# A transformer block on eight cores: who stacks the operands of head 0, who copies the second key stack, and in which step each quad is projected

## The chip, the cores and the metric
One Trainium2 chip, 8 cores, one program on all of them, no traffic between cores. The metric is the time on the device of the slowest core, in microseconds (us); the kernel before took 185.05 us (median of 3 runs).

## What is computed
The reference is a "macaron" block on x of 2 x 1024 x 128, float32:
```python
x = x + 0.5 * ffn(layernorm(x))
x = x + attention(layernorm(x))     # 16 heads of 64, rotary, causal
x = x + 0.5 * ffn(layernorm(x))
# ffn: xr, xk mix x with the token before it
#      sigmoid(xr Wr^T) * (square(relu(xk Wk^T)) Wv^T)
```
Some weights are scaled up (wq and wk by 5, their biases by 8), so the softmax needs its row maxima and the scores need near-float32 precision.

## The kernel before, in words
Four cores share a batch. Each core runs the first ffn and the second layer norm over all 1024 tokens of its batch (8 tiles of 128, in two halves, and a small halo group), and attention and the last ffn for its own 264 query columns (8 blocks of 33).

**Precision.** TensorE multiplies in a rounded float32 format. So operands are split in a head (rounded by ScalarE) and a rest (value minus head, by GpSimd or VectorE). A projection is three matmuls: head by head, head by rest, rest by head (L902). For the scores the parts are stacked in rows: KS holds a head's key heads in rows 0 to 63 and its key rests in rows 64 to 127, QS holds the query heads twice, so one matmul gives head by head plus rest by head ("first scores", L916). KB holds the key heads again and rows of ones, QB the query rests and the negated row maxima, so the "second scores" (L937) add head by rest and shift the scores by the maximum. KS and KB are rings of 5 heads, QS and QB of 8.

**Units.** Four heads are a quad (QUADS = 4). A quad has three units: u = 0 the queries (264 columns), 1 and 2 the two halves of the keys (512 columns). A unit is two fills of a PSUM bank by TensorE (`project`), four products with the rotary tables by VectorE (L681), two sums and two rests by GpSimd (`rotate`, L441, L445) and two roundings by ScalarE (L534) between them. For the unit QUICK_UNIT VectorE does sums and rests itself (L692, L696). SyncE then moves the rows of each head by DMA from parts_k into KS (L350) and KB (L353); queries go out to DRAM (L322) and back into QS and QB (L331 to L333).

**Order.** Every engine has its own hand-written queue, joined by semaphores; each runs strictly in its order. In front of the heads: first ffn, second layer norm (norm scales on GpSimd, L386, L389; normalization on VectorE, L601; GpSimd first prepares the value weights, L406 to L412, after the load of bv), the products of value and output weights (L872), the transposes (L816), the splitting of the tokens (L516, L517, L661, L663), then six units (FIRST_UNITS, quads 0 and 1). Then the first scores of head 0, its column maximum (begun by ScalarE, L543, seven steps by VectorE, L710), transposes (L953), a reduction (L715), the rows back (L959) and the shift row (L727).

Then 16 steps. Step h on TensorE: second scores of h; a fill, if a unit is due in this step (UNIT_AT: quad 2 in steps 1 to 3, quad 3 in steps 5 to 7); weighing of the tokens for head h-1, part 0 (L974); first scores of h+1, part 2; the other fill; weighing, part 1; first scores of h+2, part 0; transposes for the maximum of h+1; weighing, part 2; max rows; first scores of h+2, part 1; project_out of h-2 (L991). ScalarE in step h: three exponentials (L552), begin_max(h + 2), the rounding of the unit of step h-1, and the copy of the weighted tokens of head h-1 (L559), which waits until TensorE has weighed them. VectorE: add_output(h-3) (L742), products, maxima. At the end comes the last ffn.

TensorE's second scores wait for KB's DMAs and the shift row:
```python
pe.wait_ge(kb_loaded[slot], 16 * 2 * (h // K_RING + 1))
pe.wait_ge(aux_ready, h + 1)
```

## Time and profile before
| what | us |
|---|---|
| median of 3 runs (lowest, highest) | 185.05 (184.89, 188.21) |
| profiled execution, its own time | 184.38 |
| its span, slowest core (core 5) | 182.6 |
| spans of the other cores | 179.2 to 182.3 |
| PE (TensorE matmul) busy | 147.0 (81%) |
| DVE (VectorE) busy | 124.5 (68%) |
| POOL (GpSimd) busy | 67.7 (37%) |
| ACT (ScalarE) busy | 61.8 (34%) |

The span runs from the first to the last instruction of the core. L numbers are lines of the kernel before. SPq is the queue of SyncE, which only issues DMAs here; the time of an issue is in the chain under SPq, its flight under DMA. "[... <-X]" is how long an engine was idle before the group and who ended that.

### The profile page before, as it was taken

What the parts mean: (1) busy time and instruction counts of PE and PEld (TensorE: products, weight loads), DVE (VectorE), ACT (ScalarE), POOL (GpSimd) and SP (SyncE); (2) the same over time, 40 slices, a digit from 0 to 9 for tenths busy, and PEclk for the clock granted to TensorE, in tenths of its full rate; (3) what the DMA queues carried; (4) which work ended last, traced back from release to release, by engine and by line L of the source; (5) the groups of instructions that cost most, each with busy time, mean ns of one, the idle gap of its engine ahead of it and who ended that gap; (6) DMA issues with size and microseconds to landing.
All of it is one profiled execution on the core that took longest, in us unless ns stands there. A gap on an engine that the chain in (4) does not pass through costs nothing.

```text
span 182.6 us, 3009 instructions; the slowest of 8 cores (179.2 to 182.6 us)
## 1 busy us (share of the span) xinstructions
PE 147.0 (81%) x1000; PEld 127.5 (70%) x1000; DVE 124.5 (68%) x347; ACT 61.8 (34%) x139; POOL 67.7 (37%) x82
## 2 busy tenths in 40 slices
PE   0269976128727678999999999999999999999891
PEld 0144766017516476987999999999999999998561
DVE  1978825676999387477796989896676766744432
ACT  3045315110331345312534533446334233334011
POOL 3630199232966826430749530848300000000100
PEclk9999999655895555599999999999999999999999
DMA  4999920000359995569976699957698700000001
GB/s 129 241 175 230 357 84 7 0 0 0 76 132 248 220 215 126 151 150 247 240 180 178 153 264 221 208 146 178 139 203 180 172 2 4 0 0 4 0 0 30
DMA packets 12834, 24.15 MB, mean 132 GB/s; under 512 B 2728, under 2 KB 8979, under 8 KB 12435
## 3 DMA queue, kind: packets, MB, share of 16 engines
q1 hardware_dynamic: 12819, 23.96, 54.8%
q8 instruction: 8, 0.13, 0.3%
q14 instruction: 7, 0.06, 0.1%
HBM read 8.93 MB, written 2.43 MB: 62 GB/s over the span
## 4 chain that ended last, share of the span: by engine, by line
PE 50%; DMA 14%; SPq 14%; DVE 8%; POOL 6%; issue 4%; ACT 1%; DVEq 0%
PE PS L974 18%; DMA bv<-in_bv 8%; PE PS L991 7%; SPq L350 6%; PE PS L937 6%; PE PS L916 6%; PE PS L902 4%; DMA KS<-parts_k 3%; PE PS L953 3%; SPq L353 3%; DVE rt L681 2%; DMA q_scratch<-parts_q 2%; PE PS L822 2%; POOL parts_k L408 2%; DVE rt L692 2%
## 5 line engine op out<-in xcount | busy, mean ns | idle before, releaser
L974 PE MATMUL PS<-early,XN 128*128 128x264 f32 (+7 forms) x256 | 46.4, 316 | 0.0
L710 DVE TENSOR_TENSOR early<-PS,early 128x231 f32<-128x231 f32 (+6 forms) x112 | 32.8, 293 | 13.3 <-PE PS L926 7.8
L974 PEld LDWEIGHTS PS<-early,XN 128*128 128x128 f32 x256 | 38.0, 193 | 2.0
L441 POOL TENSOR_TENSOR rt<-rt 128x512 f32<-128x512 f32 (+1 forms) x22 | 23.4, 1083 | 21.0 <-DVE rt L681 21.0
L916 PE MATMUL PS<-QS,KS 128*128 128x264 f32 (+7 forms) x128 | 28.7, 330 | 1.1 <-DMA KS<-parts_k 1.1
L552 ACT ACTIVATE early<-PS 128x496 f32<-128x496 f32 (+1 forms) x48 | 21.0, 503 | 16.5 <-PE PS L937 16.5
L916 PEld LDWEIGHTS PS<-QS,KS 128*128 128x128 f32 x128 | 22.1, 215 | 2.3 <-issue 1.4
L681 DVE SCALAR_TENSOR_TENSOR rt<-PS,b_all,rope_k 128x512 f32<-128x512 f32 x32 | 22.2, 743 | 2.0 <-PE PS L902 1.8
L902 PE MATMUL PS<-xs,ws 128*128 128x512 f32 x48 | 17.6, 504 | 5.1 <-DVE rt L681 5.1
L445 POOL TENSOR_TENSOR parts_k<-rt,parts_k 128x512 f32<-128x512 f32 x14 | 18.0, 1306 | 7.7 <-ACT parts_k L534 7.7
L543 ACT ACTIVATE early<-PS 128x264 f32<-128x264 f32 x16 | 6.3, 392 | 39.6 <-PE PS L926 39.6
L937 PE MATMUL PS<-QB,KB 96*128 96x264 f32 (+7 forms) x128 | 18.7, 291 | 0.2 <-DVE QB L727 0.2
L816 PE MATMUL PS<-ident,XN 128*128 128x128 f32 (+2 forms) x18 | 4.5, 382 | 17.5 <-DVE XN L601 17.5
L937 PEld LDWEIGHTS PS<-QB,KB 96*128 96x128 f32 x128 | 17.3, 208 | 0.4 <-issue 0.3
L902 PEld LDWEIGHTS PS<-xs,ws 128*128 128x128 f32 x48 | 10.9, 248 | 7.7 <-DVE rt L681 5.7
L460 POOL TENSOR_TENSOR var_eps<-mv,eps 88x3 f32<-88x3 f32 x1 | 0.2, 188 | 43.1 <-DVE mv L788 43.1
L816 PEld LDWEIGHTS PS<-ident,XN 128*128 128x128 f32 (+2 forms) x18 | 2.9, 194 | 18.4 <-DVE XN L601 12.2
L715 DVE TENSOR_REDUCE neg_max<-PS 88x3 f32<-88x384 f32 x16 | 8.8, 553 | 8.8 <-PE PS L953 8.8
L991 PE MATMUL PS<-VO,Y 128*88 128x130 f32 x96 | 14.0, 282 | 0.8 <-ACT Y L559 0.5
L742 DVE SCALAR_TENSOR_TENSOR XQ<-PS,recip,XQ 88x128 f32<-88x128 f32 x48 | 13.8, 341 | 1.0 <-POOL XQ L456 0.5
L601 DVE TENSOR_SCALAR XN<-X,mv,rstd 128x128 f32<-128x128 f32 (+2 forms) x18 | 9.6, 684 | 7.2 <-POOL rstd L389 6.9
L991 PEld LDWEIGHTS PS<-VO,Y 128*88 128x88 f32 x96 | 10.9, 158 | 1.2 <-issue 0.6
(103 smaller groups left out, 202.5 us busy)
## 6 DMA issues: line engine op xcount, KB each, us to landing
KS<-parts_k SPq DMA_DIRECT2D x64, 128.0 KB, 3.1
KB<-parts_k SPq DMA_DIRECT2D x32, 128.0 KB, 2.8
q_scratch<-parts_q SPq DMA_DIRECT2D x16, 132.0 KB, 2.5
QS<-q_scratch SPq DMA_DIRECT2D x8, 264.0 KB, 4.4
rope_k<-in_rope_k SPq DMA_DIRECT2D x1, 2048.0 KB, 19.5
QB<-q_scratch SPq DMA_DIRECT2D x4, 264.0 KB, 5.0
rt<-in_w SPq DMA_DIRECT2D x1, 1024.0 KB, 6.0
rope_q<-in_rope_q SPq DMA_DIRECT2D x1, 528.0 KB, 15.4
```

What stands on the lines that cost most here:

```text
L350: sp.dma_start(KS[HALF * a:HALF * (a + 1), slot, :].bitcast(F32), parts_k[rows, g % 2, a, :]).then_inc(k_loaded[slot], 16)
L441: pool.tensor_tensor(place[:, 2 * half, :], place[:, 2 * half, :], place[:, 3 - 2 * half, :], ALU.add).then_inc(sums_ready, 1)
L445: pool.tensor_tensor(unit_parts(g, u, 2 + half), place[:, 2 * half, :], unit_parts(g, u, half), ALU.subtract).then_inc(part_rests_ready, 1)
L552: act.activation(PT[:, h % 2, PART_START[part]:PART_START[part] + n], PS[:, bank_of(h, part), 0:n], ACT.Exp).then_inc(exps_ready, 1)
L681: dve.scalar_tensor_tensor(out=rt[:, n % 2, 2 * half + k, cols], in0=PS[:, fill_bank(fill), cols], scalar=b_all[:, g, what:what + 1], in1= ...
L710: dve.tensor_tensor(place, PS[:, bank_of(h, part), start:start + cols_of(b)], place, ALU.max).then_inc(max_steps, 1)
L742: dve.scalar_tensor_tensor(out=XQ[:, t, :], in0=bank[:, t, 0:E], scalar=recip[:, h % 2, t:t + 1], in1=XQ[:, t, :], op0=ALU.mult, op1=ALU.a ...
L902: done = pe.matmul(place, weights[:, a, :], tokens[:, b, :], start=(n == 0), stop=(n == 2))
L916: pe.matmul(bank[:, start:start + cols_of(b) + extra(b)], KS[:, slot, b * P:(b + 1) * P], QS[:, h % Q_RING, b * PITCH - extra(b):], start= ...
L937: done = pe.matmul(bank[:, start:start + cols_of(b) + extra(b)], KB[:, slot, b * P:(b + 1) * P], QB[:, h % Q_RING, b * PITCH - extra(b):], ...
L974: done = pe.matmul(PS[:, Y_BANK, b * PITCH:NQ], XN[:, b, :], PT[:, h % 2, col:col + cols_of(b)], start=(b == 0), stop=(b == PARTS[2][-1][0]))
L991: done = pe.matmul(PS[0:QT, out_bank(h), t * OUT_PITCH:(t + 1) * OUT_PITCH], Y[:, h % 2, t * QT:(t + 1) * QT], VO[:, h, :], start=True, st ...
```

## The change
- The order of units is SEQUENCE, with the queries as u = 1 and the key halves as 0 and 2: only quad 0 and the query unit of quad 1 come in front of the heads; the other eight units run in steps 0, 1, 2, 3, 4, 6, 7 and 8.
- Head 0 is stacked by the engines: ScalarE writes its rounded parts, and GpSimd and VectorE its rests, straight into QS, KS and QB, with no DMA. The DMAs of queries and keys begin with head 1.
- For two units of quad 0 (SUMMED_UNITS) TensorE adds the products, by matmuls with the identity into PSUM; ScalarE rounds from there and VectorE takes the rests.
- KB's key heads are copied from KS by ScalarE, one copy of 64 x 1024 for each head, in place of two DMAs; the ones are 3 rows, loaded once by a DMA from a constant that GpSimd sets. The second scores contract 67 rows instead of 96. The memsets of QB and KB go.
- GpSimd takes the weight rests ahead of the norm scales, and the value weights in four pieces, each pair behind a normalization. ScalarE rounds the weights behind two relus. The value products (now two quads ahead of head 0's scores and two behind) and the transposes are in another order, with 16 dummy matmuls between. Tables are loaded in the order of use, x1 is stored first.
- VectorE leaves the halved ffn values in PSUM (the addition reads them there). In ScalarE's steps 1 and 2 the rounding comes ahead of begin_max; head 1's first scores come behind head 0's second scores.

```diff
-AUX = 32
+AUX = DK
 OUT_PITCH = E + 2
 UNITS = 3
-UNIT_Q = 0
-FIRST_BANKS = (MAX_BANK, PROJ_BANK, Y_BANK)
-FIRST_UNITS = [(g, u) for g in range(2) for u in range(UNITS)]
+UNIT_Q = 1
+FIRST_BANKS = (MAX_BANK, PROJ_BANK, Y_BANK, MAX_BANK, PROJ_BANK, MAX_BANK, PROJ_BANK, Y_BANK)
+SEQUENCE = [(0, 0), (0, UNIT_Q), (0, 2)] + [(g, u) for g in range(1, QUADS) for u in (UNIT_Q, 0, 2)]
+FIRST_UNITS = SEQUENCE[:4]
 FIRST_FILLS = 2 * len(FIRST_UNITS)
-QUICK_UNIT = (0, 2)
-UNIT_AT = {QUAD * g - 7 + u: (g, u) for g in range(2, QUADS) for u in range(UNITS)}
+SUMMED_UNITS = [(0, UNIT_Q), (0, 2)]
+SUM_BANKS = ((0, 1), (3, 4))
+VO_BANKS = (3, 4, 3, 4)
+UNIT_AT = dict(zip((0, 1, 2, 3, 4, 6, 7, 8), SEQUENCE[4:]))
...
+        def products_place(n):
+            return parts_k[:, 0, :, CHUNK:S] if n == 0 else rt[:, (n + 1) % 2, :, :]
...
+            sp.dma_start(wv, wv_in).then_inc(value_weights_loaded, 16)
             sp.dma_start(bv[:, :], bv_in).then_inc(value_weights_loaded, 16)
-            sp.dma_start(rope_q[:, :, :], rope_q_in).then_inc(tables_loaded, 16)
-            sp.dma_start(rope_k[:, :, :], rope_k_in).then_inc(tables_loaded, 16)
+            sp.dma_start(b_all[:, :, :], b_in).then_inc(biases_loaded, 16)
+            sp.dma_start(rope_k[:, :, 0:CHUNK], rope_k_in[:, :, 0:CHUNK]).then_inc(key_table_loaded[0], 16)
+            sp.dma_start(rope_q[:, :, :], rope_q_in).then_inc(query_table_loaded, 16)
+            sp.dma_start(rope_k[:, :, CHUNK:S], rope_k_in[:, :, CHUNK:S]).then_inc(key_table_loaded[1], 16)
+            sp.dma_start(wo, wo_in).then_inc(output_weights_loaded, 16)
             sp.dma_start(mask[:, :], mask_in).then_inc(mask_loaded, 16)
             sp.dma_start(tile_of[:, :], tiles_in).then_inc(mask_loaded, 16)
             sp.dma_start(first[:, :], first_in).then_inc(mask_loaded, 16)
             sp.dma_start(bo[:, :], bo_in).then_inc(mask_loaded, 16)
+            sp.wait_ge(keys_ones_set, 1)
+            sp.dma_start(KB[DK:DK + QTILES, :, :].bitcast(F32), ones[:, :].unsqueeze(1).to_broadcast([QTILES, K_RING, S])
+                         ).then_inc(ones_loaded, 16)
...
+                    if h == 1 and a == 0:
+                        sp.wait_ge(pe_heads_ready, 4)
+                    elif h == 1 and a == 2:
+                        sp.wait_ge(part_rests_ready, 2 * pool_units(0, 0))
+                        sp.wait_ge(pe_rests_ready, 3)
+                    elif h == 1 and a == 3:
+                        sp.wait_ge(pe_rests_ready, 4)
+                    elif h and h % QUAD == 0 and a == 0:
+                        sp.wait_ge(part_heads_ready, pool_heads(g, UNITS - 1, 1))
                     elif h % QUAD == 0 and a == 2:
                         sp.wait_ge(part_rests_ready, 2 * pool_units(g, UNITS - 1))
                     sp.dma_start(KS[HALF * a:HALF * (a + 1), slot, :].bitcast(F32),
                                  parts_k[rows, g % 2, a, :]).then_inc(k_loaded[slot], 16)
-                for a in range(2):
-                    sp.dma_start(KB[AUX + HALF * a:AUX + HALF * (a + 1), slot, :].bitcast(F32),
-                                 parts_k[rows, g % 2, a, :]).then_inc(kb_loaded[slot], 16)
+            def keep_queries_tokens():
...
+            keep_queries_tokens()
+            sp.wait_ge(pe_rests_ready, 2)
+            for h in range(1, QUAD):
+                store_query(0, h)
+            sp.wait_ge(q_stored, q_stores(1))
+            load_queries(0, 1)
             for g in range(QUADS):
-                stack_queries(g)
+                if g:
+                    stack_queries(g)
                 for h in range(QUAD * g, QUAD * (g + 1)):
-                    stack_keys(h)
-                if g == 0:
...
+                    if h:
+                        stack_keys(h)
...
-            pool.memset(QB[0:AUX, :, :].bitcast(F32), 0.0).then_inc(aux_set, 1)
...
+            for g in range(QUADS):
+                weight_rests(g)
             norm_scale(1, 0, GROUP_TILES[0], rows_of(1, GROUP_TILES[0][0]))
             norm_scale(1, 1, GROUP_TILES[1], rows_of(1, GROUP_TILES[1][0]))
-            weight_rests(1)
-            weight_rests(2)
+            pool.wait_ge(normalized, 5)
+            pool.wait_ge(value_weights_loaded, 32)
+            pool.tensor_copy(wv_first[:, :], wv[:, :, 0]).then_inc(value_weights_ready, 1)
+            pool.wait_ge(value_weights_ready, 1)
+            value_weights(0)
+            value_weights(1)
             norm_scale(1, 2, GROUP_TILES[2], rows_of(1, GROUP_TILES[2][0]))
-            weight_rests(3)
+            pool.wait_ge(normalized, 6)
+            value_weights(2)
+            value_weights(3)
+            pool.wait_ge(value_weights_ready, 1 + QUADS)
+            pool.tensor_copy(wv[:, :, 0], bv[:, :]).then_inc(value_weights_ready, 1)
...
+                if (g, u) == (0, 0):
+                    pool.wait_ge(sums_ready, 2)
+                    for half in range(2):
+                        pool.wait_ge(part_heads_ready, pool_heads(g, u, half))
+                        pool.tensor_tensor(KS[DK + HALF * half:DK + HALF * (half + 1), 0, 0:CHUNK],
+                                           place[0:HALF, 2 * half, :], unit_parts(g, u, half)[0:HALF, :],
+                                           ALU.subtract).then_inc(first_key_rests, 1)
+                        pool.wait_ge(first_key_rests, half + 1)
...
+            def round_first_keys():
+                for half in range(2):
+                    act.activation(KS[HALF * half:HALF * (half + 1), 0, 0:CHUNK],
+                                   products_place(0)[0:HALF, 2 * half, :], ACT.Copy).then_inc(first_head_rounded, 1)
+            def round_summed(k):
+                (g, u), cols = SUMMED_UNITS[k], slice(0, unit_cols(SUMMED_UNITS[k][1]))
+                for half in range(2):
+                    act.wait_ge(pe_sums_ready, 2 * k + half + 1)
+                    act.activation(unit_parts(g, u, half).bitcast(F32R), PS[:, SUM_BANKS[k][half], cols],
+                                   ACT.Copy).then_inc(pe_heads_ready, 1)
+                for half in range(2):
+                    rows, heads = slice(HALF * half, HALF * (half + 1)), unit_parts(g, u, half)[0:HALF, :]
+                    act.wait_ge(pe_heads_ready, 2 * k + half + 1)
+                    if u == UNIT_Q:
+                        for place in (QS[rows, 0, :], QS[DK + HALF * half:DK + HALF * (half + 1), 0, :]):
+                            act.activation(place, heads, ACT.Copy).then_inc(first_head_rounded, 1)
                     else:
-                        act.wait_ge(sums_ready, 2 * pool_units(g, u) - 1 + half)
-                    act.activation(unit_parts(g, u, half).bitcast(F32R), rt[:, n % 2, 2 * half, cols],
-                                   ACT.Copy).then_inc(part_heads_ready, 1)
+                        act.activation(KS[rows, 0, CHUNK:S], heads, ACT.Copy).then_inc(first_head_rounded, 1)
+            def copy_key_heads(h):
+                if h == 0:
+                    act.wait_ge(first_head_rounded, 8)
+                else:
+                    act.wait_ge(k_loaded[h % K_RING], k_loads(h))
+                if h >= K_RING:
+                    act.wait_ge(shifted, score_no(h - K_RING, 3))
+                act.activation(KB[0:DK, h % K_RING, :], KS[0:DK, h % K_RING, :], ACT.Copy).then_inc(kb_copied, 1)
...
+            copy_vo(0)
+            round_unit(0, 0)
+            round_summed(0)
+            copy_vo(1)
+            round_first_keys()
+            act.wait_ge(part_rests_ready, 2)
+            act.wait_ge(first_head_rounded, 6)
+            round_summed(1)
+            copy_key_heads(0)
+            act.activation(warm[:, :], eps[0:1, 0:1], ACT.Exp)
             begin_max(0)
-            round_unit(*FIRST_UNITS[-2])
-            begin_max(1)
+            copy_vo(2)
+            copy_vo(3)
             for h in range(H):
                 exponentials(h)
+                if h == 0:
+                    begin_max(1)
+                    copy_key_heads(1)
+                if h in (1, 2):
+                    round_unit(*UNIT_AT[h - 1])
                 if h + 2 < H:
                     begin_max(h + 2)
                 if h == 0:
                     round_unit(*FIRST_UNITS[-1])
-                if h - 1 in UNIT_AT:
+                if h > 2 and h - 1 in UNIT_AT:
                     round_unit(*UNIT_AT[h - 1])
                 if h:
                     copy_weighted(h - 1)
+                    if h + 1 < H:
+                        copy_key_heads(h + 1)
...
-            dve.memset(KB[0:AUX, :, :].bitcast(F32), 1.0).then_inc(keys_ones_set, 1)
...
-                dve.tensor_tensor(X[rows, places, :], X[rows, places, :], XN[rows, places, :],
+                dve.tensor_tensor(X[rows, places, :], values, X[rows, places, :],
...
+            split_tokens(0)
+            split_tokens(1)
+            normalize(1, 2, *group(1, 2), X, XN)
+            products(0, 0, 0)
+            split_tokens(2)
+            products(0, 0, 1)
+            products(0, UNIT_Q, 0)
+            products(0, UNIT_Q, 1)
+            products(0, 2, 0)
+            split_summed(0)
+            products(0, 2, 1)
+            split_first_head(0)
+            split_first_head(1)
+            split_summed(1)
...
+                pe.wait_ge(kb_copied, h + 1)
...
+            def begin_sums(k):
+                (g, u), cols = SUMMED_UNITS[k], slice(0, unit_cols(SUMMED_UNITS[k][1]))
+                n = unit_no(g, u)
+                if k == 1:
+                    pe.wait_ge(vo_ready, 2)
+                for a in range(2):
+                    pe.wait_ge(products_ready, 4 * n + 1 + a)
+                    pe.matmul(PS[:, SUM_BANKS[k][a], cols], ident[:, :], products_place(n)[:, a, cols],
+                              start=True, stop=False)
+            def end_sums(k):
+                (g, u), cols = SUMMED_UNITS[k], slice(0, unit_cols(SUMMED_UNITS[k][1]))
+                n = unit_no(g, u)
+                for a in range(2):
+                    pe.wait_ge(products_ready, 4 * n + 3 + a)
+                    pe.matmul(PS[:, SUM_BANKS[k][a], cols], ident[:, :], products_place(n)[:, 3 - a, cols],
+                              start=False, stop=True).then_inc(pe_sums_ready, 1)
...
+            transpose_group(1, 0)
+            transpose_group(1, 1)
+            keep_busy(9, 3)
+            project(0, 0, 0)
+            keep_busy(3, 3)
+            transpose_group(1, 2)
+            project(0, 0, 1)
+            keep_busy(4, 3)
+            project(0, UNIT_Q, 0)
+            project(0, UNIT_Q, 1)
+            value_products(0)
+            project(0, 2, 0)
+            begin_sums(0)
+            end_sums(0)
+            value_products(1)
+            project(0, 2, 1)
+            begin_sums(1)
+            end_sums(1)
+            for half in range(2):
+                project(*FIRST_UNITS[-1], half)
             pe.wait_ge(mask_ready, 2)
-            pe.wait_ge(keys_ones_set, 1)
-            pe.wait_ge(vo_ready, QUADS)
+            pe.wait_ge(pe_rests_ready, 2)
             for part in range(3):
                 first_scores(0, part)
+            value_products(2)
+            value_products(3)
             transpose_max(0)
-            first_scores(1, 0)
             max_rows(0)
-            first_scores(1, 1)
             for h in range(H):
                 second_scores(h)
+                if h == 0:
+                    pe.wait_ge(vo_ready, QUADS)
+                    first_scores(1, 0)
+                    first_scores(1, 1)
                 if h in UNIT_AT:
                     project(*UNIT_AT[h], 0, h)
                 if h:
```

## Rows read from the trace of the kernel before

**Rows 1.** The page: TensorE's granted clock in 40 equal slices.
```profile
PEclk9999999655895555599999999999999999999999
```
**Rows 2.** The chain of waits: start us, us, what (xcount).
```profile
6.97 15.16 DMA bv<-in_bv
22.46 3.61 POOL parts_k L408
...
35.47 1.02 POOL rstd L389
...
42.90 1.70 DVE rt L681 x4
...
81.50 5.09 DMA KS<-parts_k
86.63 0.49 PE PS L916 x2
```
**Rows 3.** Windows: busy us of each engine, granted clock, DMA share, GB/s.
```profile
95.00:125.00 30.00, 29.86 (x243) 28.09 (x243) 25.42 (x75) 13.07 (x32) 16.43 (x15) 1.00 0.78 187
51.30:55.80 4.50, 0.08 (x2) 0.05 (x1) 4.40 (x7) 1.26 (x2) 1.66 (x1) 0.82 0.59 140
74.80:78.00 3.20, 3.20 (x14) 2.90 (x14) 0.89 (x2) 0.69 (x2) 0.19 (x1) 0.50 0.29 85
```
**Rows 4.** Timeline of the front: start us, us, engine, line, op, out<-in.
```profile
20.42 1.02 PE L832 MATMUL PS<-early,ffn_w 128*128 128x512 f32 x2
29.59 3.01 DVE L601 TENSOR_SCALAR XN<-X,mv,rstd 128x128 f32<-128x128 f32 x4 [0.93 <-POOL rstd L389]
44.73 5.59 DVE L681 SCALAR_TENSOR_TENSOR rt<-PS,b_all,rope_k 128x512 f32<-128x512 f32 x8
```
**Rows 5.** Timeline from head 0's first scores to step 2.
```profile
60.70 0.75 PE L916 MATMUL PS<-QS,KS 128*128 128x264 f32 x2 [0.73 <-DMA KS<-parts_k]
62.09 2.41 DVE L710 TENSOR_TENSOR early<-PS,early 128x231 f32<-128x231 f32 x7 [2.95 <-ACT early L543]
66.36 1.28 ACT L552 ACT_TABLE_LOAD   x1
67.31 1.89 PE L937 MATMUL PS<-QB,KB 96*128 96x264 f32 x8
73.22 1.90 PE L937 MATMUL PS<-QB,KB 96*128 96x264 f32 x8
81.62 1.07 PE L937 MATMUL PS<-QB,KB 96*128 96x264 f32 x8 [0.20 <-DVE QB L727]
```
**Rows 6.** The chain of waits: the starts of steps 6 and 7.
```profile
108.63 0.82 PE PS L937 x8
115.67 0.82 PE PS L937 x8
```
**Rows 7.** Timeline of steps 8 to 10.
```profile
126.33 1.14 ACT L534 ACTIVATE parts_k<-rt 128x512 fp32r<-128x512 f32 x2
127.03 2.51 POOL L445 TENSOR_TENSOR parts_k<-rt,parts_k 128x512 f32<-128x512 f32 x2 [0.64 <-ACT parts_k L534]
127.37 0.38 ACT L559 ACTIVATE Y<-PS 128x264 f32<-128x264 f32 x1
128.12 1.07 PE L937 MATMUL PS<-QB,KB 96*128 96x264 f32 x8
128.63 1.29 ACT L552 ACTIVATE early<-PS 128x496 f32<-128x496 f32 x3 [0.88 <-PE PS L937]
132.66 0.39 ACT L559 ACTIVATE Y<-PS 128x264 f32<-128x264 f32 x1 [0.58 <-PE PS L974]
133.77 1.07 PE L937 MATMUL PS<-QB,KB 96*128 96x264 f32 x8
```
**Rows 8.** ScalarE's roundings (ns min/median/max) and a key DMA's landing from 114 us.
```profile
L534 ACT ACTIVATE parts_k<-rt x16: 616/627/633, 48.8 to 126.8; 128x512 fp32r<-128x512 f32 x16
L534 ACT ACTIVATE parts_q<-rt x8: 415/421/426, 45.5 to 113.9; 128x264 fp32r<-128x264 f32 x8
DMA to landing us min/median/max: 2.4/2.5/2.5
```

291 lines of the change are left out of this document (156 added, 135 removed).

## The prediction

> **What bounds the kernel now.** I read the page first, its line of TensorE's granted clock above all, then the chain of waits from the start, then the timeline of three stretches: the approach to head 0, the first two steps, and a steady step. The clock line [rows 1] is full, then about half from slice 7 to 9 and again from slice 12 to 16 (55 to 78 us). The chain [rows 2] is a relay of late things until 87 us: the load of bv, the subtraction on the value weights, GpSimd's norm scale for the second half, a long run of key DMAs issued by SyncE, and the landing of head 4's keys at 86.6. After that it is TensorE alone. The windows [rows 3] say the same: 29.86 of 30 us busy at full clock in 95 to 125. So the kernel has two parts: a front of 67.3 us that is bound by order and latency, and steps that TensorE fills. A plain step is 133.77 - 128.12 = 5.65 us [rows 7]; one with a key unit is 115.67 - 108.63 = 7.04 us [rows 6]. A saving in front counts only as far as the steps don't give it back, and whatever is put into TensorE's way in a step is paid once per step.
>
> I write S(h) for the start of the second scores of head h. In the profiled execution S(0) = 67.31, S(1) = 73.22, S(2) = 81.62 [rows 5], the first scores of head 4 start at 86.63 [rows 2], and the span is 182.6 us.
>
> **The front.** (a) GpSimd no longer waits for bv at 22.1 nor runs the 3.61 us subtraction ahead of the norm scales [rows 2]; the weight rests come first. The scale of the first half then comes some 5 us earlier, VectorE's normalization has GpSimd idle beside it (the four tiles took 3.01 us beside GpSimd's work [rows 4]; I take 1.3, near a third of a microsecond a tile), and the update of the second half starts near 25.6 instead of 32.6. That moves the last norm scale from 35.47 [rows 2] to near 28.5: 7 us. Behind it the splitting of the tokens and the first projections stood ahead of the first products; now these need only the first half's tokens and start straight behind the normalization, near 31.1, where they started at 42.90 [rows 2]. So the products begin 11.8 us earlier.
> (b) From products to head 0's first scores it was 17.8 us. Now VectorE does eight key products at 0.70 (5.59 for eight, [rows 4]), four of queries at 0.43 (1.70 for four, [rows 2]), three splittings, some 10.4 us in all, to 41.5. TensorE's sums for the last unit are four f32 matmuls of 512 columns, 0.86 apart (a pair of passes took 1.02, [rows 4]), the last two of which follow the products and the first two ScalarE's copy: the last sum is there near 44.4. ScalarE rounds it (0.63 for 512 columns, [rows 8]) and copies two pieces (1.14 for two, [rows 7]): head 0's first scores start near 46.3 instead of 60.7. No DMA is left in that ladder. ScalarE has a new wait in it, for GpSimd's rests of the first unit, and all of head 0 that ScalarE does is queued behind it; GpSimd has two sums, two pieces for head 0 and two rests to do from 35.1 (2.51 for two, [rows 7]), so it is done near 42.7, ahead of TensorE's sum; it binds only if it is over a microsecond slower.
> (c) From there to S(0) it was 6.6 us. The key copy of 1024 columns (below, 1.06) and a table load of 1.28 [rows 5] now stand on ScalarE ahead of the start of the maximum; the seven steps of the maximum stay 2.41 [rows 5]. At full clock some 0.7 us of transposes goes. I take 7.4 us, so S(0) = 53.7: 13.6 us earlier. Bounds: 51.5 if the pieces with 32 partitions cost half, 57 if ScalarE and GpSimd add half a microsecond at each of seven hand-overs.
> (d) The removed memset on VectorE (5120 elements of KB) and the one on GpSimd lie in waits for other engines: nothing. The dummy matmuls lie in TensorE's gaps at full clock: nothing; at half clock nine of them push the first projection by about 1.5 us, kept for the range. The table loads in two pieces and the later wo land before their use: nothing. SyncE's store of x1, now first in its queue, is over before the query stores.
>
> By the Trainium skill, GPSIMD Engine Reference, "Key points", GpSimd and VectorE contend when VectorE's instruction has two SBUF inputs or runs in a two-port mode. The new value-weight pieces run beside the update of the second half, whose addition now reads PSUM for one input; by that rule they don't meet. Were they to block each other all the same, the two pieces would add about 1.8 us (half of 3.61), which is inside the range for S(0).
>
> **The first steps, where part of it goes.** Step 0 now holds VectorE's query products of unit (1,1) and a key unit (1,0). The old step was 5.91 us with two key products in it; the new one adds two query products (0.88) twice over, 1.76, two more key products, 1.40, and a wait of 1.3 until ScalarE has done head 0's exponentials and begun head 1's maximum (now behind them), less 0.9 for full clock: 9.5 us. S(1) = 63.2. Step 1 has the unit (1,2): 7.04 and the copy of 0.3: S(2) = 70.6. Both were bound by half clock and by DMAs.
> Then head 4 comes too early. Its last unit (1,2) is projected in step 1, its first scores stand in step 2. From S(2): exponentials 0.5 + 1.29, half a rounding 0.63, GpSimd's two rests 2.51 [rows 7], one more issue 0.6, landing 2.5 [rows 8] = 8.0 us, while TensorE gets there at 3.7. TensorE waits some 4.3 to 5 us and starts head 4 at 78.6, against 86.63; S(3) follows 2.97 later (three tenths more than now) at 81.6, against 89.3. Of the 13.6 us, **7.7 are left**.
>
> **The steady steps.** (e) The key copy moves from SyncE to ScalarE. The DMAs it replaces cost TensorE nothing after 95 us. ScalarE's copies of 264 and 512 columns took 0.421 and 0.627 [rows 8], so 0.83 ns a column and 1.06 us for 1024 (estimate from these two). It is placed behind the copy of the weighted tokens, which starts when TensorE ends weighing (132.66), 0.29 later the next may start: done at 132.66 + 0.29 + 1.06 = 134.01, with the hand-over 134.06. TensorE's second scores wait for it and started at 133.77 [rows 7]: **0.3 us per plain step**. Everything on TensorE stands behind that wait. In a step where ScalarE rounds a key unit just before, the weighted copy itself starts at 127.37 and TensorE went on at 128.12: 127.37 + 0.29 + 1.06 + 0.05 = 128.77, 0.65 late. From S(3) on: eight plain steps, four with key rounding, 2.4 + 2.6, and the last (shorter on TensorE) 0.3 more: 5.3 us. From below it is zero if TensorE's own order hides it. From above it is 0.6 a plain step, 9 us in all, if the broken stream costs TensorE as much again; GpSimd's rate (2.51 for 1024 columns) would make it 1.75 a step, but ScalarE's own rows are nearer.
> (f) Units behind S(3): four key units and a query unit instead of three and one: 1.4 us (7.04 - 5.65).
> (g) Heads 8 and 12 have one step less between their last unit and their first scores. In step 9 rounding starts at 126.33 + 5.65, so 3.9 after S; with 0.63 + 2.51 + 0.6 + 2.5 and gaps the keys land 10.1 after S(9); they are wanted 6.3 + 2.97 = 9.3 after it: 0.8 for head 12, 0.1 for head 8. Zero to 3 us (landing was 4.3 under load).
> (h) The clock. TensorE was idle for nearly all of 51.3 to 55.8 and came out at half clock; it regained full clock after a solid stretch of 3.2 us [rows 3]. The wait for head 4 is as long, so I expect the same there: half of 3.2, 1.6 us. Between 0 and 5.
>
> **Sum.** -7.7 + 5.3 + 1.4 + 0.9 + 1.6 = +1.5 us on the span of 182.6: 184.1. The profiled execution took 184.38, 1.8 more than its span; the median of the three runs is 185.05, 0.7 more again. So **186.6 us**, against 185.05: 0.8% longer.
>
> **Rivals.**
> Forecast, given back: the front's gain is eaten by head 4's wait and the copy. 186.6; chance 0.38; its own range 183 to 190.
> Rival 1, slower: the clock. TensorE has little to do between head 0's first scores and S(0) (some 4 us with three transposes). If it falls there as at 54 us, steps 0 and 1 run on half clock: step 0 by 1.6 us longer (second scores 1.90 instead of 1.07, late exponentials), step 1, which TensorE fills, by 3.2: 191.4. It decides at S(0): half clock there, and this holds. For it: full clock ended after a gap like this one in [rows 3]; against: value products stand in the gap, and step 0 keeps TensorE busy. The slowest of eight cores counts, which speaks for it. 0.27.
> Rival 2, faster: the copy hides. If TensorE finds KB ready in each step and the clock holds through head 4's wait, 5.3 + 1.6 us go: 179.7. For it: ScalarE is busy 13.07 of 30 us in the steps [rows 3]; against: its place in ScalarE's order. 0.22.
> Rival 3: the ladder to head 0 doesn't get rid of its latency, only of its DMAs: S(0) at 57 instead of 53.7, 189.9. The trace shows no 32-partition piece on ScalarE or GpSimd. 0.13.
>
> A measurement of this kernel can tell about 2% from no change, so faster is below 181.3, slower above 188.8. Faster: rival 2 and a little of the forecast's tail, 0.25. Slower: rival 1, and about half of rival 3, 0.32. Within: 0.43. For the range I go from 179.5 to 192.5, which holds the forecast, rival 1 and 3 and the edge of rival 2.
>
> **What would show it.** S(0) near 53.7 and step 0 near 9.5 us with VectorE full; a gap of 4 to 5 us on TensorE ahead of head 4's first scores, released by the key DMA; a plain step of 5.95 us with TensorE's second scores released by ScalarE's key copy of 1.06 us; half clock behind head 4's gap. The forecast is wrong if a plain step stays at 5.65, if head 4 finds its keys loaded, or if S(0) comes outside 51 to 57.

## The result, and the profile after

The changed kernel took 193.12 us (median of 4 runs, 192.5 to 205.99), beside 184.97 for the kernel before: a ratio of 1.0442, with a 95% interval of 1.039 to 1.0493. It is 4.4% slower. The forecast was 186.6 (0.8% slower), in the range 179.5 to 192.5, so the time came out 6.5 us above it and 0.6 above the range. The highest run of the four counts as disturbed and stands in no ratio, as do one run each of e4, e9 and e11 below and four of the five of e1.

The page of the changed kernel, the line of TensorE's work and that of its granted clock in 40 slices of 4.8 us, to be laid beside [rows 1]:

```profile
PE 160.1 (84%) x1032; PEld 133.5 (70%) x1032; DVE 116.1 (61%) x350; ACT 80.0 (42%) x164; POOL 66.3 (35%) x83
PEclk9999999999957669955699999999999999999998
```
There are two dips: slices 12 to 15 (head 0's second scores and steps 0 and 1) and slices 18 to 20; the windows below part the first in two. ScalarE has 18.2 us more to do than before; 16.7 of them are its sixteen key copies (1.045 us in the mean).

The timeline of the changed kernel on its slowest core, TensorE's rows at which steps begin, and ScalarE's in a steady step; they answer to [rows 5] and [rows 7]:

```profile
45.86 0.47 PE L1040 MATMUL PS<-QS,KS 128*128 128x264 f32 x2 [1.27 <-ACT KS L610]
...
53.15 1.90 PE L1063 MATMUL PS<-QB,KB 67*128 67x264 f32 x8 [0.61 <-DVE QB L856]
...
63.04 1.88 PE L1063 MATMUL PS<-QB,KB 67*128 67x264 f32 x8 [0.21 <-DVE QB L856]
...
73.57 1.10 PE L1063 MATMUL PS<-QB,KB 67*128 67x264 f32 x8 [0.75 <-ACT KB L621]
...
81.47 0.78 PE L1040 MATMUL PS<-QS,KS 128*128 128x264 f32 x2 [3.90 <-DMA KS<-parts_k]
...
86.15 1.90 PE L1063 MATMUL PS<-QB,KB 67*128 67x264 f32 x8
...
97.07 1.09 PE L1063 MATMUL PS<-QB,KB 67*128 67x264 f32 x8
...
150.78 0.39 ACT L649 ACTIVATE Y<-PS 128x264 f32<-128x264 f32 x1 [0.58 <-PE PS L1100]
...
151.07 1.04 ACT L621 ACTIVATE KB<-KS 64x1024 fp32r<-64x1024 f32 x1
...
152.17 0.98 PEld L1063 LDWEIGHTS PS<-QB,KB 67*128 67x128 f32 x8 [0.25 <-ACT KB L621]
```
First scores of head 0 at 45.86 (60.70 before), S(0) = 53.15 (67.31), S(1) = 63.04 (73.22), S(2) = 73.57 (81.62), first scores of head 4 at 81.47 (86.63), S(3) = 86.15, S(4) = 97.07. The 14.2 us won in front are 5.2 at head 4's first scores, and 15.6 us pass from there to S(4), for work that the forecast put at 10.3. Second scores that take 1.90 us run at half clock, those of 1.09 at full.

The chain of waits of the changed kernel, at head 4's keys, at head 12's, and in the steady steps:

```profile
75.99 2.52 POOL parts_k L507 x2
78.52 0.51 SPq L392
...
79.07 2.35 DMA KS<-parts_k
...
81.47 0.78 PE PS L1040 x2
...
140.77 2.47 DMA KS<-parts_k
143.28 0.49 PE PS L1040 x2
...
146.23 1.09 PE PS L1063 x8
...
152.17 1.09 PE PS L1063 x8
...
158.12 1.09 PE PS L1063 x8
```
A plain step is 158.12 - 152.17 = 5.95 us, where it was 5.65.

Windows of the changed kernel on the same core: stretch and its length, busy us of PE, PEld, DVE, ACT and POOL, granted clock, DMA share, GB/s:

```profile
50.00:52.00 2.00, 0.53 (x3) 0.27 (x3) 1.21 (x5) 0.00 (x0) 0.00 (x0) 1.00 0.93 201
54.00:56.00 2.00, 2.00 (x12) 1.92 (x12) 0.00 (x0) 1.68 (x4) 0.00 (x0) 0.50 0.03 8
...
60.00:62.00 2.00, 0.74 (x7) 0.38 (x5) 1.97 (x5) 1.01 (x3) 0.97 (x2) 1.00 0.01 4
...
78.00:80.00 2.00, 0.00 (x0) 0.00 (x0) 0.00 (x0) 0.00 (x0) 1.89 (x3) 1.00 0.61 129
80.00:82.00 2.00, 0.53 (x2) 0.50 (x2) 0.00 (x0) 0.00 (x0) 0.00 (x0) 0.53 0.96 209
82.00:84.00 2.00, 2.00 (x14) 1.92 (x13) 0.86 (x2) 0.39 (x1) 0.00 (x0) 0.50 0.94 209
...
92.00:94.00 2.00, 2.00 (x8) 1.71 (x8) 1.21 (x5) 0.00 (x0) 0.00 (x0) 0.56 0.00 0
94.00:96.00 2.00, 1.98 (x20) 1.80 (x19) 1.55 (x4) 1.29 (x5) 0.51 (x1) 1.00 0.00 0
```
The clock falls three times. It is at half (1.2 GHz) from near 52.9, just ahead of S(0), and comes back to full (2.4 GHz) near 59.6, inside step 0. There TensorE has only 0.74 us of work in 60 to 62 us, in part because it waits 1.25 us for VectorE's reduction (L846), and from near 63.1 to 69.9 it is at half again: the second scores of S(1) take 1.88 us. So the half clock of step 1 is not what was left of the one at S(0).

The third time TensorE stands still from 77.6 to 81.5. The clock falls to half within that wait, near 80.1, and comes back to full only at 93.8, though TensorE has work without a gap from 81.5 on. That is 12.3 us. The forecast took 3.2 us for such a stretch, from the trace of before [rows 3], but that window holds only the end of a longer one. Two windows of the kernel before on its slowest core:

```profile
54.40:78.00 23.60, 18.90 (x82) 16.06 (x83) 15.45 (x37) 8.57 (x16) 12.79 (x12) 0.50 0.80 190
72.31:78.10 5.79, 5.79 (x27) 5.47 (x27) 2.55 (x7) 2.11 (x4) 2.68 (x3) 0.50 0.43 120
```
There the clock was at half for 23.6 us, with TensorE busy for 18.9 of them, and the last 5.7 us of these had no gap. The Trainium skill describes the fall (TensorE: Matmul & The Clock Gate, "HAM oscillation — how this bites in real kernels"): where waits for a DMA part blocks of matmuls, each wait brings the clock down and the block behind it runs cold. On that the trace agrees, with 3.9 us of wait and some 5 lost behind it.

By the terms of the forecast, on the profiled execution (span 190.7, forecast 184.1):

| term | forecast, us | measured, us | difference |
|---|---|---|---|
| (a) to (c) front, S(0) | 53.7 | 53.15 | -0.6 |
| step 0 | 9.5 | 9.89 | +0.4 |
| step 1 | 7.35 | 10.53 | +3.2 |
| head 4's first scores behind S(2) | 8.0 | 7.90 | -0.1 |
| from there to S(4), with (h) | 2.97 + 7.34 + 1.6 | 15.60 | +3.7 |
| S(4) to the end, with (e), (f), (g) | 93.6 | 93.6 | 0.0 |

The differences sum to 6.6 us. Both large ones, step 1 and the stretch behind head 4's wait, are TensorE's clock.

### The profile page after: what moved, and what is told of

Same layout as the page of the kernel before. It is cut to its first block, busy times and chain, and to the rows that moved or that the text cites. A ratio compares the mean times of both kernels' runs of the same rounds, so it can differ in the third digit from the quotient of the medians.

```text
span 190.7 us, 3088 instructions; the slowest of 8 cores (188.6 to 190.7 us)
## 1 busy us (share of the span) xinstructions
PE 160.1 (84%) x1032; PEld 133.5 (70%) x1032; DVE 116.1 (61%) x350; ACT 80.0 (42%) x164; POOL 66.3 (35%) x83
## 4 chain that ended last, share of the span: by engine, by line
PE 57%; ACT 11%; DVE 10%; POOL 8%; DMA 5%; issue 5%; SPq 2%; ACTq 0%; DVEq 0%; POOLq 0%
PE PS L1100 18%; PE PS L1063 9%; PE PS L1022 6%; PE PS L1040 6%; PE PS L1118 5%; ACT KB L621 3%; POOL ws L453 3%; DMA KS<-parts_k 3%; POOL rstd L438 2%; PE PS L1079 2%; ACT parts_k L587 2%; DMA X<-in_x 2%; DVE early L841 2%; PE PS L944 2%; SPq L392 2%
## 5 line engine op out<-in xcount | busy, mean ns | idle before, releaser
L1100 PE MATMUL PS<-early,XN 128*128 128x264 f32 (+7 forms) x256 | 48.1, 324 | 0.0
L1100 PEld LDWEIGHTS PS<-early,XN 128*128 128x128 f32 x256 | 40.1, 201 | 2.7
L642 ACT ACTIVATE early<-PS 128x496 f32<-128x496 f32 (+1 forms) x48 | 21.2, 502 | 15.6 <-PE PS L1063 15.6
L495 POOL TENSOR_TENSOR rt<-rt 128x512 f32<-128x512 f32 (+1 forms) x18 | 19.3, 1095 | 21.5 <-DVE rt L792 21.5
L792 DVE SCALAR_TENSOR_TENSOR rt<-PS,b_all,rope_k 128x512 f32<-128x512 f32 x28 | 19.7, 745 | 9.0 <-PE PS L1022 9.0
L1063 PE MATMUL PS<-QB,KB 67*128 67x264 f32 (+7 forms) x128 | 19.9, 302 | 3.7 <-ACT KB L621 2.6
L1063 PEld LDWEIGHTS PS<-QB,KB 67*128 67x128 f32 x128 | 18.1, 216 | 6.7 <-ACT KB L621 5.6
L1022 PE MATMUL PS<-xs,ws 128*128 128x512 f32 x48 | 19.1, 515 | 0.7 <-issue 0.7
L507 POOL TENSOR_TENSOR parts_k<-rt,parts_k 128x512 f32<-128x512 f32 x12 | 15.1, 1276 | 12.7 <-ACT parts_k L587 12.7
L846 DVE TENSOR_REDUCE neg_max<-PS 88x3 f32<-88x384 f32 x16 | 8.8, 552 | 13.6 <-PE PS L1079 13.5
L621 ACT ACTIVATE KB<-KS 64x1024 fp32r<-64x1024 f32 x16 | 16.7, 1045 | 0.0
L507 POOL TENSOR_TENSOR parts_q<-rt,parts_q 128x264 f32<-128x264 f32 x6 | 4.4, 746 | 24.3 <-ACT parts_q L587 24.3
```

The lines of the kernel that those rows point to most:

```text
L495: pool.tensor_tensor(place[:, 2 * half, :], place[:, 2 * half, :], place[:, 3 - 2 * half, :], ALU.add).then_inc(sums_ready, 1)
L507: pool.tensor_tensor(unit_parts(g, u, 2 + half), place[:, 2 * half, :], unit_parts(g, u, half), ALU.subtract).then_inc(part_rests_ready, 1)
L621: act.activation(KB[0:DK, h % K_RING, :], KS[0:DK, h % K_RING, :], ACT.Copy).then_inc(kb_copied, 1)
L642: act.activation(PT[:, h % 2, PART_START[part]:PART_START[part] + n], PS[:, bank_of(h, part), 0:n], ACT.Exp).then_inc(exps_ready, 1)
L792: dve.scalar_tensor_tensor(out=products_place(n)[:, 2 * half + k, cols], in0=PS[:, fill_bank(fill), cols], scalar=b_all[:, g, what:what + ...
L1022: done = pe.matmul(place, weights[:, a, :], tokens[:, b, :], start=(k == 0), stop=(k == 2))
```

## The experiments

The kernel before, run beside each group of runs, took 184.3 to 186.2 us (medians), so a difference of about 1 us between two of these medians says little by itself.

Theory A: each cost is separate. TensorE's standstill ahead of S(0) and ahead of head 4 is paid twice, once as time and once as half clock behind it; the key copy costs 0.3 us a plain step by its place on ScalarE. The rivals say in each case that something else takes the cost's place. "Before" is the kernel before on the same chip. In the table S(0) and the steps are those of the slowest core of the profiled execution.

```
run                      S(0)   step 0  step 1  step 2  step 3  plain   median   ratio to before [95%]
changed kernel           53.15   9.89   10.53   12.58   10.92   5.95    193.12   1.0442 [1.039, 1.0493]
e1_copy_early            52.92   9.90    9.99   13.44   10.56   5.65    193.88   none
e2_fill_first            55.84   9.00   10.18   12.57   10.72   5.95    194.09   1.0563 [1.051, 1.0616]
e3_fill_head4            53.80   9.89   10.54   10.82    7.34   5.95    187.46   1.0188 [1.0147, 1.023]
e4_head4_keys            54.38   9.89   10.54    6.68    7.35   5.94    183.99   0.9998 [0.9965, 1.0032]
e5_copy_by_dma           52.76   9.89    9.93   12.54    9.28   5.64    190.71   1.0305 [1.0204, 1.0407]
e6_units_a_step_earlier  53.60   9.96   10.35   12.60   10.79   5.95    191.28   1.0321 [1.0241, 1.04]
e7_query_products        54.21   9.72   10.53   12.57   10.95   5.94    192.99   1.04 [1.03, 1.05]
e8_all                   55.90   8.40    8.39   11.45    7.05   5.65    180.31   0.9723 [0.9648, 0.9799]
e9_all_head4_earlier     55.31   8.39    8.40    8.71    7.05   5.65    177.58   0.9615 [0.9565, 0.9666]
e10_orders_only          54.37   9.74    8.40   10.57    9.85   5.65    182.86   0.9916 [0.9859, 0.9974]
e11_products_only        54.53   8.99   10.54   11.05    7.34   5.94    187.72   1.0166 [1.0099, 1.0232]
e12_orders_and_head4     53.81   9.72   10.00    8.55    7.05   5.65    178.56   0.9692 [0.965, 0.9734]
```

### The wait for head 4: filled, and taken away

**e3_fill_head4** puts 18 matmuls whose result nobody reads into the wait, behind head 2's exponentials:

```
+                if part == 0 and h == QUAD:
+                    pe.wait_ge(exps_ready, n - SCORE_BANKS + 1)
+                    keep_busy(18, bank_of(h, part))
```


> 18 dummy matmuls (some 4 us at full clock) in TensorE's wait for head 4's keys, into the bank that its first scores take next. The wait itself stays. Theory A (the wait costs twice: once by itself, once by half clock behind it, 5.3 us by the steps' lengths): steps 2 and 3 after the wait fall from 5.0 and 10.6 us to 3.0 and 7.4, the time by 5 us, near 188. Theory B (half clock there comes from the steps themselves): granted clock as before, time 193 or longer.

Measured: 187.46 us, 5.7 below the changed kernel. The windows of this run on its slowest core, at the same places as above:

```profile
78.00:80.00 2.00, 2.00 (x12) 0.89 (x11) 0.50 (x2) 0.00 (x0) 2.00 (x3) 1.00 0.61 131
...
82.00:84.00 2.00, 1.97 (x18) 1.69 (x17) 0.92 (x3) 0.72 (x3) 0.00 (x0) 1.00 0.92 205
```
The wait is no shorter. Head 4's first scores still start 7.9 us behind S(2) (82.11 against 74.23). But the clock stays full, and the stretch from S(2) to S(4) is 18.2 us instead of 23.5.

**e4_head4_keys** takes the wait itself away: head 4's keys are sent from the rows of quad 0, which lie ready, with SyncE's waits for the later ones moved to head 5, and ScalarE's wait before it writes over the rows of quad 0 taking in head 4's load as well. Head 4's output is therefore that of other keys; the work is the same.

```
-                                 parts_k[rows, g % 2, a, :]).then_inc(k_loaded[slot], 16)
+                                 parts_k[rows, g % 2 if h != QUAD else 0, a, :]).then_inc(k_loaded[slot], 16)
```


> Head 4's key stack is loaded from the rows of head 0 in quad 0, which are there in time, so head 4 is computed with wrong keys; all DMAs, copies and matmuls are the same in number and size, and the waits for quad 1 go to head 5. Theory A (head 4's last unit comes too late for its first scores): the gap on TensorE of 4 us goes, and with it the half clock behind it; 9 us less, near 184. Theory B (something else is late too, the queries of head 4, VectorE or the next heads' keys): less than 4 us.

Measured: 183.99 us, as fast as before. The timeline of this run on its slowest core:

```profile
74.81 1.10 PE L1063 MATMUL PS<-QB,KB 67*128 67x264 f32 x8 [0.75 <-ACT KB L621]
...
78.54 0.50 PE L1040 MATMUL PS<-QS,KS 128*128 128x264 f32 x2
...
81.49 1.09 PE L1063 MATMUL PS<-QB,KB 67*128 67x264 f32 x8
```
TensorE goes into head 4's first scores 3.73 us behind S(2), at full clock. So head 4's late keys cost 9.1 us in all. Of these 5.7 are the half clock behind the wait (e3 gives them back), and the rest, 3.4, the wait itself.

### The clock at S(0)

**e2_fill_first** puts 8, 2 and 3 such matmuls around head 0's first maximum:

```
             value_products(3)
+            pe.wait_ge(vo_ready, 3)
+            keep_busy(8, 3)
             transpose_max(0)
+            keep_busy(2, 3)
             max_rows(0)
+            keep_busy(3, 3)
```


> 13 dummy matmuls (8, 2 and 3) in TensorE's gaps between the value products and head 0's second scores. Theory A (TensorE comes to S(0) at half clock because of that gap, and steps 0 and 1 pay for it): the second scores of head 0 take 1.1 us instead of 1.90, step 0 falls from 9.9 to 9.4, step 1 from 10.5 to 7.5 us; 3 to 3.5 us less, near 190. Theory B (steps 0 and 1 are bound by VectorE's products and the relay between the engines): the clock is full, but the time stays within 1 us of 193.

Measured: 194.09 us, a little slower than the changed kernel. One line of the windows on core 1, the slowest (191.8 us), and three on core 3 (187.6 us):

```profile
48.00:50.00 2.00, 2.00 (x11) 2.00 (x11) 1.39 (x4) 0.81 (x2) 0.00 (x0) 0.50 0.91 205
```
```profile
52.00:54.00 2.00, 2.00 (x17) 1.54 (x15) 1.28 (x3) 0.96 (x3) 0.00 (x0) 1.00 0.41 92
...
58.00:60.00 2.00, 0.87 (x3) 0.42 (x3) 1.93 (x6) 0.27 (x1) 1.44 (x2) 0.60 0.02 4
60.00:62.00 2.00, 1.32 (x8) 1.30 (x9) 1.58 (x5) 0.00 (x0) 1.75 (x2) 0.50 0.77 189
```
Core 3 comes to S(0) at full clock, has step 0 in 9.05 us and then loses the clock inside step 0, where TensorE waits for VectorE; its step 1 is long all the same. Core 1 had lost the clock already, before the added matmuls. The eight took 3.54 us there, 0.44 each, where those of e3 took 0.22 (18 in 4.05), and S(0) came at 55.84. In the changed kernel core 1 had also lost the clock that early, with S(0) at 54.66, so about 1.2 of the delay is the added matmuls'. The other seven cores end at 186.7 to 188.4 us, against 188.6 to 190.7 in the changed kernel. Theory A held for step 0 only, and since the slowest core sets the time, this edit alone doesn't pay.

### The key copy

**e1_copy_early** issues the copy for head h+1 behind head h's exponentials instead of behind the weighted copy:

```
                 exponentials(h)
+                if h and h + 1 < H:
+                    copy_key_heads(h + 1)
...
-                    if h + 1 < H:
-                        copy_key_heads(h + 1)
```


> ScalarE's key copy of head h+1 stands right behind the exponentials of step h instead of behind the copy of the weighted tokens; the work is the same. Theory A (the copy costs by its place: TensorE waits for it in every step): a plain step falls from 5.94 to 5.65 us, a step with a key rounding loses 0.65, the second scores are no longer released by ScalarE's copy, and the time falls by about 5 us, from 193.1 to 188. Theory B (the added load on ScalarE costs, wherever it stands, because exponentials and the start of the maximum come later): no step gets shorter, 193.

The timeline of this run, a steady step on the slowest core:

```profile
151.11 1.05 ACT L621 ACTIVATE KB<-KS 64x1024 fp32r<-64x1024 f32 x1
153.98 0.39 ACT L649 ACTIVATE Y<-PS 128x264 f32<-128x264 f32 x1 [0.58 <-PE PS L1100]
...
155.06 0.98 PEld L1063 LDWEIGHTS PS<-QB,KB 67*128 67x128 f32 x8
155.09 1.06 PE L1063 MATMUL PS<-QB,KB 67*128 67x264 f32 x8
```
TensorE's weight load no longer waits for the copy, the plain step is 5.65 us and that with a key's rounding 7.05. As a step length, theory A is shown. As a whole time it isn't. The profiled execution took 188.76 us, the other four 193.8 to 194.6, with three or four cores at 190 to 193 us and a mean clock near 0.90, while the others stay between 184.5 and 189.3; those runs have no trace, so which stretch they lost is open. From S(4) to the end the trace is 3.4 us shorter (90.2 against 93.6) and not 5, as the shorter steps lengthen the wait for head 12's keys: that step is 7.43 us, 1.8 above a plain one. One thing the trace does show: the copy now stands ahead of the rounding of head 4's last unit, and head 4's first scores start 8.75 us behind S(2) (81.56 against 72.81).

**e5_copy_by_dma** undoes the copy instead; SyncE fills KB for heads 1 to 15 by two transfers a head, as in the kernel before:

```
+                for a in range(2):
+                    sp.dma_start(KB[HALF * a:HALF * (a + 1), slot, :].bitcast(F32),
+                                 parts_k[rows, g % 2, a, :]).then_inc(kb_loaded[slot], 16)
```


> This run takes ScalarE's copy of the second key stack out for heads 1 to 15 (head 0 keeps it) and lets SyncE fill that stack with two transfers a head, as the kernel before does. Theory A (the copy's place behind the key's and value's rounding is what lengthens the later steps): a step with no rounding falls from 5.94 to 5.65 us and one with a key's from 7.68 to 7.04, as they did in the run with the copy early, and the wait for head 4's keys stays (steps 2 and 3 of 12.6 and 10.9 us); the whole is 4 to 5 us shorter, 188 to 189. Rival B (the sixteen extra transfers of the first quad take SyncE's issue time and the queue's, so that head 4's keys are later still): the steps fall as in A, but head 4's first scores begin 1 to 3 us later than S(2) + 7.9, and the whole is 190 to 192.

Measured: 190.71 us, and neither theory whole. The steps fall as A says (5.64 and 7.05), and head 4 is not later (7.86 us behind S(2)), so B's place is wrong. But at head 12 the gain is lost again on two cores, the slowest among them: the step with head 12's first scores and the one behind it take 8.17 and 8.44 us (7.2 to 7.4 and 5.65 on the other cores), and from S(4) to the end this core needs 93.6 us, as in the changed kernel. What it gained lies in the steps ahead of S(4). Head 8's step is 7.05 and lost nothing. The chain of this run at head 12:

```profile
136.45 2.38 DMA KS<-parts_k
...
138.87 0.50 PE PS L1042 x2
...
142.42 1.55 PE PS L1068 x8
...
150.75 0.82 PE PS L1068 x8
```
TensorE waits for the key transfer there as in the changed kernel, and this time it loses the clock behind it (second scores with 1.55 us in the chain, against 0.82 a step later). Whether the untraced runs of e1 lost it here too isn't shown.

### Head 12's wait, and VectorE in step 0

**e6_units_a_step_earlier**:

```
-UNIT_AT = dict(zip((0, 1, 2, 3, 4, 6, 7, 8), SEQUENCE[4:]))
+UNIT_AT = dict(zip((0, 1, 2, 3, 4, 5, 6, 7), SEQUENCE[4:]))
```


> This run lets the rounding of the last three units of the key's and value's rest follow exponentials 5, 6 and 7 instead of 6, 7 and 8, so that head 12's rows are sent a step earlier. Theory A (head 12's keys end the wait of TensorE at 143.28 us, and nothing else of those steps changes): the step of 7.2 us in which head 12's first scores lie falls to about 5.94, and the whole is 1.3 us shorter, about 191.8. Rival B (head 5's step takes the rounding that head 8's had, a step that is full of query products on VectorE): the steps only trade places, and the whole stays within 0.5 us of the changed kernel.

Measured: no step over 5.95 us is left in the last third (139.25, 145.19, 151.14 start steps, where the changed kernel has one of 7.2), and 191.28 us, 1.8 less. From S(4) to the end the trace has 92.4 us, 1.2 less, which is A's 1.3; where the other 0.6 went isn't shown.

**e7_query_products** has VectorE do the products of query unit (1,1) ahead of head 0's maximum:

```
+            products(*FIRST_UNITS[-1], 0)
+            products(*FIRST_UNITS[-1], 1)
```


> This run moves VectorE's products of query unit (1,1) ahead of head 0's maximum, where VectorE stands idle between 46.5 and 48.7 us. Theory A (VectorE's work between head 0's maximum and head 1's scores sets step 0): S(0) stays at 53.2 to 53.6 and step 0 falls from 9.9 to 8.2 to 8.5 us, the whole by 1.5 us. Rival B (TensorE, which runs step 0 at half clock, or the relay of the value's weights sets step 0): step 0 stays at 9.5 us or more and the whole within 0.5 us of the changed kernel.

Measured: step 0 is 9.72 us, 0.17 shorter, and the time 192.99: rival B. Step 0 is at half clock here too (second scores 1.89 us), and there VectorE's time is worth little. At full clock it is worth more: step 0 is 8.40 us with this edit (e8) and 8.99 without (e11).

### The pieces together

**e8_all** takes e1, e6, e7 and e3's 18 matmuls, with 4, 1 and 2 ahead of head 0 instead of 8, 2 and 3, and 5 and 2 more around head 1's maximum:

```
+                if h == 0:
+                    pe.wait_ge(exps_ready, 3)
+                    keep_busy(5, bank_of(0, 2))
                 if h + 1 < H:
                     transpose_max(h + 1)
+                if h == 0:
+                    keep_busy(2, bank_of(0, 2))
```


> This run puts the pieces together: the copy early, products of query unit (1,1) early, the rounding of units a step earlier, and short matrix products without a reader in TensorE's three waits (7 ahead of the first scores, 7 in head 0, 18 in the wait for head 4's keys). Theory A (the costs are separate and each was sized right): S(0) 53.3, step 0 8.5, step 1 7.4, steps 2 and 3 10.8 and 7.1, plain steps 5.65, no wait at head 12; span about 175 and the time 176 to 179 us, 4% under the kernel before. Rival B (the clock of the first heads falls whatever TensorE is given, as step 1 did in the run with products ahead of head 0 alone): step 1 stays at 10 us or more and the time is 180 to 184. Rival C (head 4's keys come by work on GpSimd that does not move when the heads do, so that shorter steps 0 and 1 only lengthen the wait): first scores of head 4 stay at 80 to 81 us, and the time is 180 to 182.

Measured: 180.31 us, 2.8% below before (by the interval 2.0 to 3.5%). Steps 0 and 1 are 8.4 us each, so rival B as it was put (step 1 of 10 us or more) is out, though its range for the time, 180 to 184, holds the result. The clock still falls in step 1, for a shorter time:

```profile
66.00:68.00 2.00, 2.00 (x7) 1.60 (x6) 1.40 (x2) 2.00 (x4) 0.39 (x1) 0.50 0.27 43
```
Three terms were larger than A said. S(0) is 55.9 on the slowest core, which like core 1 of e2 is at half clock before the added matmuls. Step 1 is 8.4 and not 7.4. And head 4's first scores start 8.8 us behind S(2), because of the early copy. Rival C had them at 80 to 81 us whatever the steps do, with a time of 180 to 182; the 81.47 of the slowest core and the 180.31 come near that by luck. They follow S(2) on every core: 81.47 with S(2) at 72.69 on core 3, 77.46 with S(2) at 68.69 on core 7. So C is out.

**e9_all_head4_earlier** has ScalarE round head 4's last unit ahead of head 2's exponentials, SyncE wait for each half of the rests by itself, and 10 matmuls in head 4's wait instead of 18:

```
+                if h == 2:
+                    round_unit(*UNIT_AT[1])
                 exponentials(h)
...
-                    elif h % QUAD == 0 and a == 2:
-                        sp.wait_ge(part_rests_ready, 2 * pool_units(g, UNITS - 1))
+                    elif h % QUAD == 0 and a >= 2:
+                        sp.wait_ge(part_rests_ready, 2 * pool_units(g, UNITS - 1) - 3 + a)
```


> This run is the one with all pieces, and head 4's last key unit comes to GpSimd sooner: ScalarE rounds it ahead of head 2's exponentials, SyncE waits for each half of the rest by itself, and 10 products instead of 18 stand in the wait. Theory A (in the run before, head 4's first scores began at 81.47 because ScalarE came to that rounding only behind the exponentials and the key copy, 75.31, and GpSimd at 76.01; TensorE stands for nothing else there): the rounding begins at the end of GpSimd's piece, 73.8 or so, head 4's first scores 1.6 us earlier against S(2), step 2 of 9.8 instead of 11.45, and the time about 178.7 us. Rival B (head 2's exponentials, moved back by 1.2 us, delay head 2's own products or the maximum of head 3, and with them S(3)): step 2 stays at 11 us or more, and the time at 180.3.

Measured: 177.58 us, a ratio of 0.9615. The timeline of this run at head 4:

```profile
73.12 2.51 POOL L507 TENSOR_TENSOR parts_k<-rt,parts_k 128x512 f32<-128x512 f32 x2
73.73 1.27 ACT L642 ACTIVATE early<-PS 128x496 f32<-128x496 f32 x3
...
76.08 2.32 PE L946 MATMUL PS<-filler 128*128 128x512 bf16 x10
...
78.09 0.54 PE L1045 MATMUL PS<-QS,KS 128*128 128x264 f32 x2
```
Head 4's first scores start 6.0 us behind S(2) (72.10 on this core), not 8.8, and step 2 is 8.71. That is A's mechanism with a larger size than its 1.6 us: GpSimd's last piece now starts 1.0 us behind S(2), where it was 3.3 (76.01 against 72.69 in e8). What each of the three edits brought isn't shown. Head 2's exponentials, moved back, lengthen no step. Step 1 is still 8.40 on the slowest core, where the clock is at half from near 65 to 69, against 6.76 on core 0, which keeps the full clock.

**e10_orders_only** leaves all added matmuls out of e9, **e11_products_only** has the added matmuls of e8 on the changed kernel with no order edit, and **e12_orders_and_head4** is e10 with the 10 matmuls in head 4's wait.

> This run has the order edits of the one with all pieces and head 4's keys sooner, and none of the products without a reader. Theory A (the clock of the first heads falls by TensorE's idle time, which the order edits leave): steps 0 and 1 stay at 9.5 to 10.3 and 9.5 to 10.5 us, the step behind the wait for head 4's keys at half clock at 10 us or more, and the time is the changed kernel's 193.1 less 4 (copy), 1.3 (head 12) and 1.6 (head 4), 186 to 187. Rival B (the wait for head 4's keys, 1.6 us shorter, is no longer enough to bring the clock down): the step behind it falls to 7.1, and the time is 182 to 183.

> This run has the products without a reader of the run with all pieces (7 ahead of the first scores, 7 in head 0, 18 in the wait for head 4's keys) and no edit of an order. Theory A (the costs are separate): the changed kernel's 193.1 less 5.6 for the wait of head 4 as measured before, and less 2.5 to 4 for steps 0 and 1, which fall to 8.4 to 9 us each: 184 to 185. Rival B (the products of head 0 only hold TensorE up, as they did for its slowest core in the run with products ahead of head 0 alone): 187 or more.

> This run has the order edits and the 10 products in the wait for head 4's keys, and none ahead of head 0 or in it. Theory A (with the orders mended, the products of head 0 are worth their place: they take step 0 from 9.7 to 8.4 us and step 1 from 9.9 to 8.4 on most cores): step 3 is 7.05 us, steps 0 and 1 are as with the orders alone, and the time lies between the run with orders alone and the one with all, nearer to 180 us. Rival B (as on the changed kernel, where the products of head 0 brought the slowest core nothing, they bring nothing here): the time is that of the run with all pieces, 177 to 178 us.

Measured: 182.86, 187.72 and 178.56 us. Against the changed kernel the orders alone bring 10.3 us and the added matmuls alone 5.4. The sum, 15.7, is what both bring together in e9: 193.12 - 177.58 = 15.5. So the two groups add up. Their pieces don't in the same way: the matmuls in head 4's wait bring 5.7 us on the changed kernel (e3) and 4.3 with the orders mended (e10 to e12), those of head 0 bring -0.3 (e3 to e11) and 1.0 (e12 to e9).

In e10 the half clock stayed behind the standstill at S(0) on all cores and behind head 4's on seven of eight, as A says. But A's time (186 to 187) was too high, and the measured 182.86 lies in rival B's 182 to 183, though B's mechanism, a step 3 of 7.1 us, is true of core 4 alone. From S(4) to the end the run is 6.2 us shorter than the changed kernel, where A took 5.3 for copy and head 12, and the steps ahead of S(4) are 5.4 shorter, most of it in steps 1 and 2 (S(0) is 1.2 later on its slowest core). Step 1 is 8.4 on that core, where A said 9.5 to 10.5.

In e11 the added matmuls of head 0 brought the slowest core nothing (e3 without them has 187.46), which is rival B. In e12 the time lies 1.0 us above e9 with intervals that overlap a little: that the matmuls of head 0 earn something once the orders are mended is likely and not settled. B's 177 to 178 was missed by 0.6 and A's 180 by 1.4.

The run with the orders alone shows how narrow the matter of the clock is. The timeline on core 4 of that run (span 174.5 us), and then on core 2 (180.4 us):

```profile
77.28 0.49 PE L1042 MATMUL PS<-QS,KS 128*128 128x264 f32 x2 [1.90 <-DMA KS<-parts_k]
79.96 1.07 PE L1065 MATMUL PS<-QB,KB 67*128 67x264 f32 x8
```
```profile
78.55 0.62 PE L1042 MATMUL PS<-QS,KS 128*128 128x264 f32 x2 [1.91 <-DMA KS<-parts_k]
83.08 1.91 PE L1065 MATMUL PS<-QB,KB 67*128 67x264 f32 x8
92.93 1.07 PE L1065 MATMUL PS<-QB,KB 67*128 67x264 f32 x8
```
The wait is the same to 0.01 us. One core comes out of it at full clock, the other, like the six that are left, at half, and core 2 ends 5.9 us later than core 4 (1.25 us of which it had already at S(2)). The slowest of eight cores sets the time, so here it was paid twice although one core had escaped.

## Why the prediction was wrong, point by point

- **The front, (a) to (d): right.** S(0) came at 53.15 against 53.7, and head 0's first scores at 45.86 against 46.3. The normalization of four tiles took 1.11 us against the 1.3 taken, and the key copy 1.05 against 1.06. The value-weight pieces of GpSimd took 2.03 us for two, both with VectorE's update beside them and without it. By the Trainium skill (GPSIMD Engine Reference, "Key points") GpSimd and VectorE contend when VectorE's instruction has two SBUF inputs, which the update hasn't, and the trace agrees: the two didn't meet.
- **Steps 0 and 1: the first step that failed.** The forecast put them at full clock, 9.5 and 7.35 us, and left the half clock to rival 1, at a chance of 0.27, though its own [rows 1] show half clock in this place before. TensorE had 0.53 us of work in 50 to 52 us, and the second scores of head 0 took 1.90 us. That is rival 1 at the point where it was to decide. The two steps took 20.4 us, 3.6 above the forecast, where rival 1 said 4.8. All of it is the clock. Two windows of e11, step 0 on core 2 and step 1 on core 0, show each step at full clock, at 9.0 and 7.3 us (e11 has seven added matmuls in step 0; e2, without them there, has 9.05):

```profile
51.71:60.71 9.00, 6.90 (x48) 5.06 (x49) 7.40 (x19) 3.50 (x8) 4.20 (x6) 1.00 0.16 35
```
```profile
63.50:70.80 7.30, 6.51 (x48) 5.90 (x48) 6.07 (x15) 4.04 (x8) 6.10 (x6) 1.00 0.71 168
```
  Together that is 0.5 less than the forecast, so the half clock cost 4.1. Rival 1's mechanism was right only in part. It let one fall, ahead of S(0), last through both steps, but the clock came back in step 0 and fell again behind TensorE's waits there; e2, where all eight cores start S(0) at full clock, gain 0.8 to 0.9 us in step 0 and still start S(1) at half, shows that the two falls are separate.
- **Head 4: place and lateness right.** The wait was 3.9 us, released by the key transfer, with the first scores 7.9 us behind S(2).
- **(h), the clock behind that wait: mis-sized, the second step that failed.** It was put at 1.6 us, half of a stretch of 3.2 us at half clock in the trace of before, and within 0 to 5. It measured 5.3 in the trace and 5.7 in e3, above its own bound. The row was misread: those 3.2 us are the end of 5.7 us without a gap, and of 23.6 us at half clock. But 5.7 us would have given only 2.9. Here the stretch without a gap lasted 12.3 us, and why it is longer stays open.
- **(e), (f), (g): right.** A plain step is 5.95, one with a key's rounding 7.68, and from S(4) to the end it is 93.6 us as forecast. e1, with the copy elsewhere, has 5.65 and 7.05. Head 12's wait was 1.3 us, 0.5 over its term.
- **The choice between the cases.** Rival 1, at 191.4, had the half clock at both places, and the measured time is rival 1 with its 4.8 us come out at 3.6 and (h) at 5.3. Counted from the forecast it is 186.6 + 0.4 + 3.2 + 3.7 - 0.6 - 0.1 = 193.2. The range was too narrow for its own terms: rival 1 with (h) at its bound of 5 gives 194.8, and the range ended at 192.5.

The experiments also show that the change as such wasn't the loss. With its orders mended and TensorE kept busy in three places (e9), it takes 3.9% less than the kernel before.

## What to carry to other kernels

Price a wait of TensorE twice: the time of the wait, and the work behind it at half clock. For the upper bound take the longest stretch at half clock in any trace, from where the clock fell to where it came back and not from a window inside it, and widen the range by all such terms together. When a kernel's front gets shorter, list which later transfer had been hidden by it and compute its lateness from the step that feeds it. Matmuls without a reader pay where TensorE is known to stand still at full clock; placed where the clock may be down already, they cost twice their time.

## What the runs showed of the hardware that was not expected

- The granted clock stayed at half for 12.3 us of matmuls without a gap (81.5 to 93.8 in the changed kernel), and in the kernel before it came back after 5.7 us without a gap (72.3 to 78.0). The Trainium skill says that activity releases the gate (TensorE: Matmul & The Clock Gate, "What's actually happening"). The trace agrees so far that in both places the clock came back while TensorE was working, but after very different stretches, and what sets their length wasn't found.
- Two cores of one run, with waits of 1.90 and 1.91 us at the same place, had full clock on the one and half on the other (e10; seven of its eight cores came out at half).
- The same added matmuls kept the clock on one core and delayed another, which had lost it before them (e2).
